# The last experts of a mixture layer: where the gate is applied, who multiplies the last hidden units, and the banks of the last product

### Which function is being tuned?

```python
g = jnp.einsum('bsh,ehf->ebsf', x, w_gate)      # 8 experts, f = 512
u = jnp.einsum('bsh,ehf->ebsf', x, w_up)
h = jax.nn.silu(g) * u
expert_out = jnp.einsum('ebsf,efh->ebsh', h, w_down)
...
out = jnp.einsum('ebsh,bse->bsh', expert_out, cw)   # cw: weight of each expert for each row
...
x = x + gb * _L1_ffn_ref(h, ...)                # gb: one gate value for each of the 128 columns
```

### Which lines change?

Four things, all for the last batch only. (1) The down weights of experts 6 and 7 are multiplied by the gate into a new tile `wdg` on VectorE, at units 5 and 9, and `down` uses that tile; the gate and the residual go onto `acc` after expert 5. (2) The list of steps has `gu` of unit 31 ahead of `down` of unit 28. (3) For unit 31 ScalarE takes the tanh first and copies afterwards, and VectorE, not GpSimd, multiplies `hs` by `th`. (4) Expert 7's products go to `O` for the first two blocks of 128 rows and to `Y` for the other two; a semaphore comes after the second block, and VectorE adds each block straight to `acc` in one instruction.

```diff
+    if ends:
+        i = steps.index((k, ("gu", NF - 1)))
+        steps[i - 1:i + 1] = steps[i], steps[i - 1]
...
 # GpSimd
             def gu(ph, n):
+                if ph.last and n == NF - 1:
+                    return
...
 # ScalarE
+                if ph.last and n == NF - 1:
+                    act.wait_ge(hs_up.sem, hs_up.at(ph.path, f, n - 2))
+                    act.activation(th[:, n % 2, :], unit(ph, "gu", n)[:, 0, :], TANH, scale=0.5).then_inc(th_up.sem, 1)
+                    act.wait_ge(down_ps.sem, down_ps.at(ph.path, f, n - NH))
+                    act.activation(hs[:, turn(ph, n), :], unit(ph, "gu", n)[:, 1, :], COPY, scale=0.5
+                                   ).then_inc(s_copied, 1)
+                    return
...
 # VectorE
+                if ph.last and n == NF - 1:
+                    dve.wait_ge(gs_up.sem, gs_up.at(ph.path, f, n))
+                    dve.wait_ge(s_copied, 1)
+                    dve.tensor_tensor(hs[:, turn(ph, n), :], hs[:, turn(ph, n), :], th[:, n % 2, :], ALU.mult
+                                      ).then_inc(s_lasths, 1)
...
+            def gate_last(ph, n):
+                xr, gate = xres[:, ph.par, :, :], gates[:, ph.par, 3, :]
+                for i in range(2):
+                    if n == 5 + 4 * i:
+                        dve.tensor_tensor(wdg[:, i, :, :], wd[:, E1 - 2 + i, :, :],
+                                          gate.unsqueeze(1).broadcast_to([P, FC, D]), ALU.mult).then_inc(s_fold, 1)
+                if n == FC * (E1 - 2) + 1:
+                    dve.wait_ge(acc_up.sem, acc_up.at(ph.path, ph.k, E1 - 3))
+                    dve.tensor_tensor(acc[:, :, :], acc[:, :, :], wide(gate), ALU.mult).then_inc(A.sem, A.add())
+                    dve.wait_ge(A.sem, A.n)
+                    dve.tensor_tensor(acc[:, :, :], acc[:, :, :], xr, ALU.add).then_inc(s_gated, 1)
...
+                if ph.last and e == E1 - 1:
+                    dve.wait_ge(acc_up.sem, acc_up.at(ph.path, f, e - 1))
+                    for c in range(NC):
+                        if c == 0:
+                            dve.wait_ge(half_ps, 1)
+                        if c == 2:
+                            dve.wait_ge(down_ps.sem, down_ps.at(ph.path, f, n))
+                        half_ys = ys if c < 2 else Y
+                        i = dve.scalar_tensor_tensor(acc[:, c, :], half_ys[:, c, :], w[:, c, e:e + 1], acc[:, c, :],
+                                                     ALU.mult, ALU.add)
+                        if c % 2:
+                            i.then_inc(fout_up.sem, 1)
+                    return
...
 # TensorE
+                if ph.last and n == NF - 1:
+                    pe.wait_ge(s_lasths, 1)
...
-                    pe.wait_ge(acc_up.sem, acc_up.at(ph.path, f, e - 2 if ph.last else e - 1))
+                    pe.wait_ge(acc_up.sem, acc_up.at(ph.path, f, e - 2 if ph.last and e < E1 - 1 else e - 1))
+                w = wd[:, e, fc, :]
+                if ph.last and e >= E1 - 2:
+                    pe.wait_ge(s_fold, e - E1 + 3)
+                    w = wdg[:, e - E1 + 2, fc, :]
                 for c in range(NC):
+                    two = ph.last and e == E1 - 1 and c >= 2
+                    i = mm((Y if two else products(ph, e))[:, c, :], hs[:, turn(ph, n), c * P:(c + 1) * P], w,
...
+                    if ph.last and n == NF - 1 and c == 1:
+                        i.then_inc(half_ps, 1)
```

More of the change, by code:

```diff
@@ L190, in path_steps, with mixture_steps @@
         mix()
-    rest, then = mixture[-2:], mixture_steps(last)
+    rest, then = mixture[-2:], mixture_steps(last, True)
     steps += mixture[:-2] + [then[0], rest[0], then[1], rest[1]] + then[2:]
     return steps
-def mixture_steps(k):
+def mixture_steps(k, ends=False):
     steps = []
@@ L369, in build_program @@
         acc = sb("acc", [P, NC, D])
+        wdg = sb("wdg", [P, 2, FC, D])
         ws = (w0[:, :, :].rearrange("p a n -> p (a n)")[:, 0:4 * FF]
@@ L507, in build_program @@
         last_up = signal("last_up", 1, 0)
+        half_ps = sem("half_of_last_product")
+        s_lasths = sem("last_hidden_units")
+        s_copied = sem("last_up_units_copied")
+        s_fold = sem("gate_in_last_experts")
+        s_gated = sem("others_gated")
         full_ps = signal("full_ps", 1, 0, 1)
@@ L1275, in down @@
             def down(ph, n):
                 f, e = ph.k, n // FC
+                if ph.last:
+                    gate_last(ph, n)
                 if n % FC != FC - 1:
                     return
+                xr, ys, w = xres[:, ph.par, :, :], products(ph, e), cw[:, ph.par, :, :]
+                if ph.last and e == E1 - 1:
[11 more added lines that the diff above has]
+                    return
@@ L1279, in down @@
                 dve.wait_ge(down_ps.sem, down_ps.at(ph.path, f, n))
-                xr, ys, w = xres[:, ph.par, :, :], products(ph, e), cw[:, ph.par, :, :]
                 if e == 0:
@@ L1289, in down @@
                 dve.wait_ge(acc_up.sem, acc_up.at(ph.path, f, e - 1))
+                if ph.last and e == E1 - 2:
+                    dve.wait_ge(s_gated, 1)
                 if e < E1 - 1:
@@ L1294, in down @@
                     i.then_inc(acc_up.sem, 1)
-                    if e < E1 - 2:
+                    if ph.last or e < E1 - 2:
                         return
@@ L1617, in down @@
                 f, e, fc = ph.k, n // FC, n % FC
-                pe.wait_ge(hs_up.sem, hs_up.at(ph.path, f, n))
+                if ph.last and n == NF - 1:
+                    pe.wait_ge(s_lasths, 1)
+                else:
+                    pe.wait_ge(hs_up.sem, hs_up.at(ph.path, f, n))
                 if n == 0 and ph.first:
@@ L1626, in down @@
                 elif fc == 0:
-                    pe.wait_ge(acc_up.sem, acc_up.at(ph.path, f, e - 2 if ph.last else e - 1))
-                for c in range(NC):
-                    i = mm(products(ph, e)[:, c, :], hs[:, turn(ph, n), c * P:(c + 1) * P], wd[:, e, fc, :],
-                           start=fc == 0 and c == 0, stop=fc == FC - 1 and c == NC - 1, skip_group_check=True)
+                    pe.wait_ge(acc_up.sem, acc_up.at(ph.path, f, e - 2 if ph.last and e < E1 - 1 else e - 1))
[3 more added lines that the diff above has]
+                    w = wdg[:, e - E1 + 2, fc, :]
+                for c in range(NC):
+                    two = ph.last and e == E1 - 1 and c >= 2
+                    i = mm((Y if two else products(ph, e))[:, c, :], hs[:, turn(ph, n), c * P:(c + 1) * P], w,
+                           start=fc == 0 and c in ((0, 2) if two else (0,)),
+                           stop=fc == FC - 1 and (c == NC - 1 or ph.last and e == E1 - 1 and c == 1),
+                           skip_group_check=True)
+                    if ph.last and n == NF - 1 and c == 1:
+                        i.then_inc(half_ps, 1)
                 i.then_inc(down_ps.sem, 1)
```

### What did one profiled run look like?

How to read it: one execution, slowest core, us unless ns; L and a number is a source line. 1 busy time by engine, 2 the same in 40 slices (tenths; PEclk the granted TensorE clock), 3 DMA queues, 4 the chain that set the end, 5 groups by cost and what they waited for, 6 DMA issues and landing times.

```text
span 594.6 us, 8727 instructions; the slowest of 8 cores (588.8 to 594.6 us)
## 1 busy us (share of the span) xinstructions
PE 558.0 (94%) x3164; PEld 351.4 (59%) x3164; DVE 375.1 (63%) x683; ACT 337.0 (57%) x508; POOL 268.9 (45%) x224
## 2 busy tenths in 40 slices
PE   7899999999999999899988999999999989999994
PEld 6544455545554556444455445366767767888884
DVE  4557856785678555858676775875643376755554
ACT  4356664676466555445546556756566655555651
POOL 3146643664456445455222012405234445566663
PEclk9899999999999999889999899999999997999998
DMA  7207650000000000000000000000000000000000
GB/s 175 77 0 191 202 142 1 1 2 17 2 2 0 1 1 0 2 0 2 2 0 1 2 0 1 2 0 1 1 1 2 1 1 0 15 5 1 1 1 24
DMA packets 11169, 13.04 MB, mean 22 GB/s; under 512 B 1360, under 2 KB 8944, under 8 KB 11120
## 3 DMA queue, kind: packets, MB, share of 16 engines
q1 hardware_dynamic: 11120, 12.41, 7.8%
HBM read 11.86 MB, written 0.55 MB: 21 GB/s over the span
## 4 chain that ended last, share of the span: by engine, by line
PE 64%; DVE 18%; issue 8%; ACT 6%; POOL 2%; DMA 1%; SPq 0%; POOLq 0%; ACTq 0%; DVEq 0%
PE ring L1322 38%; PE O L1322 13%; PE Y L1322 9%; DVE nm L1195 3%; DVE nm L1068 3%; PE Y L1418 2%; DMA Pt<-wqkv 1%; ACT nrm L839 1%; DVE st L1040 1%; DVE th L1270 1%; ACT th L961 1%; DVE acc L1292 1%; POOL rstd L733 1%; PE ring L1592 1%; ACT Pt L930 1%
## 5 line engine op out<-in xcount | busy, mean ns | idle before, releaser
L799 POOL TENSOR_TENSOR hs<-hs,th 128x512 f32<-128x512 f32 x64 | 93.3, 1459 | 100.2 <-DVE th L1270 100.1
L1322 PE MATMUL O<-Pt,V 128*64 128x512 f32 (+1 forms) x512 | 105.2, 621 | 0.0
L867 ACT ACTIVATE Pt<-ring 128x1024 f32<-128x1024 f32 x64 | 65.4, 1022 | 60.5 <-PE ring L1322 59.1
L1322 PE MATMUL ring<-hT,w 128*128 128x512 f32 (+1 forms) x336 | 93.9, 415 | 2.3 <-DVE w L1002 1.0
L1270 DVE SCALAR_TENSOR_TENSOR th<-th,ring 128x512 f32<-128x512 f32 x64 | 44.0, 687 | 80.6 <-ACT th L961 80.4
L1068 DVE TENSOR_REDUCE nm<-ring 128x2 f32<-128x1024 f32 x64 | 75.2, 1220 | 28.4 <-PE ring L1322 28.2
L930 ACT ACTIVATE Pt<-ring 128x1024 f32<-128x1024 f32 x64 | 65.1, 1023 | 41.3 <-PE ring L1322 41.0
L1322 PE MATMUL ring<-qk 64*128 64x512 f32 x512 | 84.1, 438 | 4.4 <-DVE nm L1068 2.0
L1195 DVE TENSOR_REDUCE nm<-ring 128x2 f32<-128x1024 f32 x64 | 76.1, 1221 | 18.5 <-PE ring L1322 18.2
L747 POOL TENSOR_TENSOR PS<-PS,Pt 128x1024 f32<-128x1024 f32 x32 | 76.4, 2387 | 16.4 <-ACT Pt L867 15.7
L1322 PEld LDWEIGHTS ring<-qk 64*128 64x128 f32 x512 | 44.7, 190 | 51.7 <-issue 24.6
(11 more groups left out here) (191 smaller groups left out, 740.0 us busy)
## 6 DMA issues: line engine op xcount, KB each, us to landing
wgu<-wgu SPq DMA_DIRECT2D x8, 512.0 KB, 10.8
wd<-wd SPq DMA_DIRECT2D x8, 256.0 KB, 11.6
biasd<-tabx SPq DMA_DIRECT2D x1, 2048.0 KB, 12.6
xin<-x SPq DMA_DIRECT2D x4, 256.0 KB, 3.1
Pt<-wqkv SPq DMA_DIRECT2D x1, 768.0 KB, 8.2
Pt<-wmod SPq DMA_DIRECT2D x2, 256.0 KB, 4.9
out<-acc SPq DMA_DIRECT2D x4, 128.0 KB, 1.8
wgate<-wmod SPq DMA_DIRECT2D x2, 128.0 KB, 7.2
```

Source lines behind the costliest of these rows:

```text
L799: pool.tensor_tensor(hs[:, turn(ph, n), :], hs[:, turn(ph, n), :], th[:, n % 2, :], ALU.mult).then_inc(hs_up.sem, 1)
L867: act.activation(Pt[:, jc, :, :], unit(ph, "sc0", p, jc)[:, :, :], EXP, scale=SCALE0).then_inc(p0_up.sem, 1)
L1322: return pe.matmul(o, lhsT, rhs, start=start, stop=stop, **k)
```

### What were the times without the change?

| | |
|---|---|
| median of three runs | 594.3 us (593.84 to 595.72) |
| the profiled execution, its own time | 596.34 us |
| its span on the slowest core, core 2 | 594.6 us |
| spans of the 8 cores | 588.8 to 594.6 us |
| TensorE / VectorE / ScalarE / GpSimd busy | 94% / 63% / 57% / 45% |
| one unit of this mixture (GpSimd starts at 574.29, 576.58, 578.86) | 2.29 us |
| last `gu` (unit 31): start on TensorE | 582.16 us |
| `down` of unit 28, unit 29: start on TensorE | 581.35, 583.64 us |
| `down` of unit 30: start, idle of TensorE ahead of it | 585.70 us, 1.01 us, released by GpSimd |
| last VectorE instruction ends | 590.28 us |
| output transfers, two of 128 KB, issue to landing | 2.9 us |

### Did it help?

Run time went down by 0.56%.

| | before | after |
|---|---|---|
| median, same chip, 8 runs each | 595.48 us (593.84 to 596.61) | 592.6 us (591.48 to 593.27) |
| ratio | | 0.9944, 95% interval 0.9927 to 0.9961 |
| profiled span, slowest core | 594.6 us (core 2) | 591.2 us (core 3) |
| spans of the 8 cores | 588.8 to 594.6 us | 584.6 to 591.2 us |
| A: start of unit 26's silu to the end of the last `down` | 14.68 us | 13.55 us |

The ratio stands for 0.56% of 595.48 us, 3.3 us (2.3 to 4.3 us); the two medians lie 2.9 us apart. The rows A, B and C cut the end of each trace at the same places. A and B agree on all 8 cores of a kernel within 0.03 us, where the granted clock of TensorE was 1.00, its upper level (2.4 GHz), from the silu of unit 26 to the last product, so differences of a tenth of a us can be read there that the timed medians don't show.

The account below looks back on a forecast made before the run. TensorE was taken to bound the mixture until unit 29 (2.29 us a unit), then the path leaves it. Gains of 1.0, 0.3 and 1.4 us make 2.7, less 0.3: 594.3 - 2.4 = 591.9 us, range 590.6 to 593.5.

Parts of the forecast that it names:

- The additions to VectorE in the stretch bound by TensorE cost nothing: Until unit 29, two folds like the 0.83 us gating, plus gating and residual moved to unit 25, fit VectorE's idle time, costing nothing.
- First term: At the mixture's end, without gating and residual ahead, unit 30's silu and its product come about 1.0 us sooner.
- Second term: At the end, unit 31's hidden units no longer queue on GpSimd; the two last products run back to back, giving 0.3 us.
- Third term: Behind the last product VectorE has two weighted additions, about 0.6 us, in place of 2.04 us: 1.4 us gained.
- 0.3 us off for the clash of unit 31's product with GpSimd: At the end, VectorE's product of unit 31 overlaps GpSimd's on unit 30; 0.3 us taken off the gain.
- The way to a slower kernel: Folds and gating delay silus, down product 28 holds TensorE: two or three 1 us stalls, 596.4 us; slower by over 0.3%: 0.06.
- The output transfers shift whole: After the last VectorE instruction, the output transfers should move as a whole; no gain or loss was priced for them.

### Why was the prediction right in its range and where its steps missed?

The main cause is a shorter end of the mixture. VectorE no longer gates and adds the residual ahead of the silu of unit 30, and unit 31 no longer queues on GpSimd, so the last down product ended 1.13 us sooner; for expert 7 VectorE then had four instructions in place of six and started them while TensorE still worked on the second bank, so it ended 0.80 us behind that product in place of 2.09 us. From the silu of unit 26 to the last VectorE instruction the kernel took 16.76 us before and 14.35 us after, 2.4 us less, as forecast. A second cause, not forecast, is 1.33 us in the last output transfer. The time came to 592.6 us beside 595.48 us for the kernel before on the same chip, a ratio of 0.9944 (0.9927 to 0.9961), some 3.3 us (2.3 to 4.3 us); 591.9 us had been forecast from 594.3 us, with a range of 590.6 to 593.5 us. So the time lies in the range. By the traces the gain is 3.7 us, larger than forecast. That the time itself lies within 0.7 us of the forecast is in part luck: the three runs that it started from have a median 1.2 us below that of all eight.

- *The additions to VectorE in the stretch bound by TensorE cost nothing.* Wrong by 0.25 us. The two folds of the gate into the down weights cost nothing: on every core of both kernels the silu of unit 26 came 60.0 us behind that of unit 0. But the residual addition, moved to unit 25, met GpSimd's product and took 1.65 us instead of 0.69 us. It started 0.56 us into a product of 1.66 us, and ended 0.55 us behind it. Two VectorE products met GpSimd in the same way: unit 31's in the changed kernel (0.72 us) and the same one with only unit 31 changed (1.26 us) ended 0.54 and 0.55 us behind it, whatever their start. It looks as if VectorE stood still until GpSimd was done. Unit 30's products started 0.25 us late for it. The page "SBUF — State Buffer" of the Trainium skill, section "Who interferes with whom", says that a VectorE instruction with two SBUF inputs contends with a GpSimd instruction that reads SBUF, and calls the ports that they share an exclusive lock; these three rows agree with it.
- *First term, 1.0 us, the silu of unit 30 sooner.* It came 0.69 us sooner, as the 0.25 us of the line above were lost ahead of it, and it isn't a term of its own. With the gate alone moved the last down product ended 0.25 us later than before, because unit 31's own chain (tanh, silu, product on GpSimd) was just as long: before, the silu of unit 31 ended at 585.65 us, just as GpSimd came free of unit 30.
- *Second term, 0.3 us, unit 31 off GpSimd.* With only the work of unit 31 changed (its products a unit sooner, its `hs` times `th` on VectorE) the last down product came 0.43 us sooner, and the timed ratio was 1.0001. Added to a kernel that already had the moved gate and the two banks it brought 2.07 us (16.42 to 14.35 us). The first two terms together took 1.13 us off the time to the last down product, beside 1.3 us forecast for both; the sum was nearly right, the split into terms was not. The two ways were equally long, and only shortening both, as the change does, moves the end.
- *Third term, 1.4 us, behind the last product.* Right to 0.1 us: 2.09 to 0.80 us, 1.29 us. Of that 0.84 us came with the gate alone (1.24 us left) and 0.45 us with the second bank.
- *0.3 us off for the clash of unit 31's product with GpSimd.* It didn't come: the two overlapped for 0.18 us only, GpSimd took 1.27 us and VectorE 0.72 us. The residual addition lost 0.25 us instead, so that the sum came out at 2.4 us is luck in part: two misses that cancel.
- *The way to a slower kernel (596.4 us): the moved gating ahead of silus that TensorE needs, and `down` of unit 28 held by VectorE's additions of expert 6.* Both are real, and small. The first is the 0.25 us above. For the second, with the gate moved and two banks but the old order of steps TensorE idled 0.46 us there, and the kernel's end came 0.25 us later than with the gate alone. The earlier product of unit 31 hides it in the changed kernel.
- *The output transfers shift whole.* This step failed, and it is the whole difference between the 2.4 us forecast and the 3.7 us of the traces. The second transfer took 3.1 to 3.9 us before and 2.3 to 2.4 us after, and from VectorE's end to the end of the span went 4.12 us before and 2.79 us after (means of 8 cores). Before, a 16 KB fetch of TensorE's instructions ran while the transfer did, and one sixteenth of the transfer paused until it was done, for up to 1.1 us. After, that fetch starts 1.9 to 2.8 us behind VectorE's end, when the transfer is done but for at most its last packets (the last one starts 1.8 to 2.0 us behind VectorE's end), and there is no such pause. With TensorE kept from leaving until both transfers had landed, and nothing else changed in the kernel before, the second transfer took 2.1 to 2.7 us on seven of eight cores and 3.0 us on one, at the old 0.98 us between the two issues; with VectorE put later in the changed kernel, so that the transfer met the fetch again, it took 2.9 to 3.7 us, at the same 0.52 us between the two issues. The distance between the two transfers isn't the cause.

The parts of the trace add up to 3.7 us, the timed ratio to 3.3 us with 2.3 to 4.3 us. For the single parts the timed ratios (0.9985 for the gate alone, 1.0001 for unit 31 alone, 0.9981 for gate and two banks without unit 31) are too coarse to rank them; the ranking rests on the traces, where all 8 cores agree.

### What carries over to other kernels?

Before pricing the end of a kernel term by term, follow every way into the last instruction and note how much slack the second longest has; where two end together (here to within 0.1 us), shortening one is worth nothing and the terms can't be added. Moving an instruction into VectorE's idle time isn't free if it meets GpSimd there, so price it by a row where the two overlap. And the last store is part of the path: look at what the DMA engines do while it runs, the fetches of instructions as the engines leave included.

### What did the runs show of the hardware?

- When TensorE leaves its part of the program, 16 KB are fetched twice on the queue of instructions q8: 0.9 to 1.5 us behind the start of its branch, and again 3.0 to 4.3 us later, on all 8 cores of all nine traced kernels. When TensorE was kept waiting for VectorE or for the landing, its branch and both fetches moved together. That they are TensorE's rests on this, and on their number, 28 on a core with 6,328 weight loads and products, 226 for each, waits not counted. The page "Runtime: NRT & Kernel Launch" of the Trainium skill, section "Instruction fetch mechanics", says that each engine's sequencer refills its instructions in blocks of 16 KiB, 256 instructions, through a DMA queue of its own, and that a taken branch out of the window forces a fetch. On q8 the traces agree with the 16 KB; that it is the branch that forces the two fetches is read from their place behind it. The only other queue of instructions in the traces, q14, moves 8 KB at a time, so the size of the block holds here for q8 alone.
- Such a fetch holds back one sixteenth of a 128 KB transfer that meets it, for up to 1.12 us, and the landing with it: 3.1 to 3.9 us after the issue in the kernel before, against 2.1 to 2.3 us on the five cores where no fetch held a part back while TensorE waited for the landings. A fetch of 8 KB on q14 held one back for up to 0.52 us.
- Leaving costs TensorE itself time: its last branch took 3.3 to 3.7 us in the kernel before, where it starts 3.2 us ahead of VectorE's end. With TensorE waiting for VectorE it started 0.04 us behind that end and took 3.6 to 4.1 us, and TensorE became one of the last engines to finish (from VectorE's end to the end of the span 4.24 us, ratio 1.0018). Neither more work nor a wait on TensorE at the end made the kernel faster.
- In the changed kernel VectorE's own end of program now ties with the landing: on core 3 its last bookkeeping instruction ahead of the engines' common end starts at 590.82 us and SyncE sees the landing at 590.86 us, and on the other cores the two lie within 0.13 us. That both now bound the 2.8 us is read from the trace alone; no run changed VectorE's leaving.
